# Order of the last pipeline steps of an attention and expert kernel: the first normalisation and y ahead of later reciprocals, z's copy sooner, one expert output per step moved to the step's end

## The chip, the cores and the metric

The kernel runs on one core of a Trainium2 chip. The metric is device time in microseconds (us). Five engines work side by side, each through its own list of instructions in program order, and they meet only at semaphores: TensorE (PE; its weight loads are shown as PEld), VectorE (DVE), ScalarE (ACT), GpSimd (POOL), and SyncE (SP), which issues the transfers. An engine whose next instruction waits for a semaphore stands still, and so does everything behind that instruction on that engine.

## The reference

Eight entries of 128 tokens with 128 features. Cut to what matters:

```python
x = x + attn(cond(x))                       # 16 heads of 64, after a small gated mixture
# then, per entry:
x3 = x2 + relu(x2 @ W1 + b1) @ W2 + b2      # adapter chosen by the entry's language
u  = norm(x3) * gamma + beta                # the first normalisation
y  = norm(u) * ln1_w
u2 = u + attention(y @ c_attn) @ c_proj     # causal, 16 heads of 8
z  = norm(u2) * ln2_w
# router: softmax(z @ router_w), the two best of 8 experts, weights scaled to sum 1
out = x2 + u2 + sum_e weight_e(z) * gelu(z @ w1_e) @ w2_e      # e over the 8 experts, F = 256
```

All eight experts are computed for all tokens; the weights of the experts not picked are zero.

## The kernel before

**Pipeline.** The program is one software pipeline of 14 steps (numbers 0 to 13), in which each entry passes through stages. In step s the stages work on these entries (`at_step`): `a` = s-2 is in the adapter, the first normalisation, y and the projection to q, k, v; `n2` = s-4 is in the scores and exponentials of the second attention; `c2` = s-5 is in the product of its probabilities with v; `r` = s-6 is in z and the router. Entries with a number over 7 don't exist, so that stages fall away at the end. Steps from 9 on (`late_from`) are written by functions of their own, `late_step`, one on each of PE, ACT and DVE. This case is about them. Step 9 is the last with an entry in stage `a` (entry 7), with n2 = 5, c2 = 4, r = 3. Step 10 has n2 = 6, c2 = 5, r = 4; step 11 has n2 = 7, c2 = 6, r = 5; step 12 has c2 = 7, r = 6; step 13 has r = 7.

**The second attention.** Its 16 heads are taken in four groups of four, g = 0 to 3; "(6,2)" below is group 2 of entry 6. For each group PE computes the scores (L731, L733), DVE the negated row maximum (`rowmax`, L1231), ACT four exponentials with their row sums (`exponentials`, L1020), DVE the reciprocal of the sums (`inverse`, L1236), POOL multiplies by it (`normalise`, L444, 1.04 us each), PE transposes the result (L663), ACT copies it to SBUF (L1030), PE multiplies with v (L744). Scores use two PSUM banks in turn, so that scores of group m wait until the exponentials of group m-2 are done. At the end of a step PE already makes group 0 of the next step (`first_of_next`).

**Entry a.** After the adapter DVE makes x3 and its variance (`adapter_sum`). POOL computes 1/sqrt of it (`power`, L449). DVE applies it (`first_norm`: L1258, L1339, L1340, and the variance of u, L1253 to L1255); POOL does a second `power`; DVE makes y (`y_out`: L1258 and L1348); PE transposes y (L709); DVE copies it (`y_copies`, L1357); PE projects (L714 to L716); DVE copies q, k and v (`qkv_copies`, L1363, L1367). POOL splits q and k into three bf16 pieces each (`split`, L456 to L460), and SP packs them by transfers through DRAM (L377 to L387), for which the scores of that entry, two steps later, wait.

**z.** PE transposes z into bank 7 (`z_transpose`, L762), but only when DVE has copied `oT2` (L1408), the attention output of the next entry, out of that bank; `oT2` waits for the last product with v of the step. DVE copies the transposed z to `zT` (L1418). With entry 3, 5 or 7 a group of two entries is complete: PE makes the router's logits (L767), DVE takes their maximum away (`router_shift`, L1271 to L1274) and marks the two best (`router_picks`), POOL raises e to them (`router_exp`, L466), DVE forms the weights in the next step (`router_weights`, L1298 to L1301).

**Experts.** The work is cut into 32 units: unit k is expert k mod 8 on the two entries of group k // 8. Its input product (`moe_in`, L789, "chunk k"), its gelu on ACT (L1049), its output product (`moe_out`, L809, "unit k") and the addition to `acc` on DVE (`moe_add`, L1313, two instructions) are placed by two tables, `chunks_at` and `units_at`, by step and place: 0 to 3 behind the groups of the attention, then "w", "a", "b", "c", "d" at the end of a step. Exponentials and gelu need different tables of ACT, and each change of table takes 1.28 us on ACT. Chunk n waits for gelu n-2, chunk 9 also for the addition of unit 7; unit k waits for its gelu and, from k = 10 on, for the addition of unit k-2. Chunk 8, the first of the second group, waits for the `zT` of entry 3; chunk 16 for that of entry 5.

## Time and profile before

| | |
|---|---|
| time, median of 3 runs (lowest, highest) | 342.88 us (342.8, 343.68) |
| the profiled execution: its own time, its span | 346.04 us, 344.1 us |
| mean granted clock of TensorE | 0.985 of full speed |
| PE busy | 320.3 us, 93% of the span |
| PEld busy | 249.5 us, 72% |
| DVE busy | 194.9 us, 57% |
| ACT busy | 191.9 us, 56% |
| POOL busy | 125.0 us, 36% |
| chain that ended last | PE 73%, DVE 10%, ACT 7%, issue 6%, DMA 2% |

The span runs from the first to the last instruction of the profiled execution; its own time is 1.94 us longer, and lies 3.16 us over the median of the other runs. Busy shares are means over the whole span. The chain that ended last is followed back from the last instruction, at each step to what released it. The late steps stand in the last quarter of the span: step 9 from about 262 us, step 10 from 282.5, step 11 from 296.3, step 12 from 310.8, step 13 from about 325. A duration that the view gives for a matmul overlaps the next one, so the distance between starts is the pace.

### The profile page before, as it was taken

What the parts mean: (1) busy time and instruction counts of PE and PEld (TensorE: products, weight loads), DVE (VectorE), ACT (ScalarE), POOL (GpSimd) and SP (SyncE); (2) the same over time, 40 slices, a digit from 0 to 9 for tenths busy, and PEclk for the clock granted to TensorE, in tenths of its full rate; (3) what the DMA queues carried; (4) which work ended last, traced back from release to release, by engine and by line L of the source; (5) the groups of instructions that cost most, each with busy time, mean ns of one, the idle gap of its engine ahead of it and who ended that gap; (6) DMA issues with size and microseconds to landing.
All of it is one profiled execution on the core that took longest, in us unless ns stands there. A gap on an engine that the chain in (4) does not pass through costs nothing.

```text
span 344.1 us, 7573 instructions
## 1 busy us (share of the span) xinstructions
PE 320.3 (93%) x2524; PEld 249.5 (72%) x2524; DVE 194.9 (57%) x623; ACT 191.9 (56%) x688; POOL 125.0 (36%) x177
## 2 busy tenths in 40 slices
PE   8999999989999999998999999799899789889996
PEld 6457955764788877776677776568698678678886
DVE  1812235523334494958658686686776867464662
ACT  2221123154673747478597685895867729884132
POOL 3100200001322245446646455657444555244130
PEclk9999999999999999999999999989999969999999
DMA  4997570530006611414051130320402315000000
GB/s 131 298 341 220 160 236 1 141 84 0 2 0 224 128 29 50 85 60 82 24 107 28 49 74 23 92 51 28 91 2 64 54 44 89 0 18 0 4 14 17
DMA packets 51298, 27.05 MB, mean 79 GB/s; under 512 B 26428, under 2 KB 47804, under 8 KB 51132
## 3 DMA queue, kind: packets, MB, share of 16 engines
q1 hardware_dynamic: 50828, 26.49, 29.2%
q8 instruction: 21, 0.34, 0.4%
q14 instruction: 17, 0.14, 0.2%
q10 hardware_dynamic: 432, 0.08, 0.1%
HBM read 21.97 MB, written 3.67 MB: 75 GB/s over the span
## 4 chain that ended last, share of the span: by engine, by line
PE 73%; DVE 10%; ACT 7%; issue 6%; DMA 2%; SPq 1%; DVEq 0%; ACTq 0%
PE bank L627 8%; PE bank L663 7%; PE bank L809 6%; PE bank L563 6%; PE pair L645 5%; PE bank L687 5%; PE bank L577 4%; PE bank L539 4%; PE pair L789 4%; PE bank L789 4%; PE bank L543 3%; PE bank L630 3%; PE bank L678 2%; ACT ew L1020 2%; PE bank L744 2%
## 5 line engine op out<-in xcount | busy, mean ns | idle before, releaser
L444 POOL TENSOR_TENSOR prob<-prob,rinv 128x512 f32<-128x512 f32 x32 | 33.3, 1042 | 88.4 <-DVE rinv L1236 88.3
L1020 ACT ACTIVATE prob<-pair,negmax 128x128 f32<-128x128 f32 x128 | 45.0, 364 | 12.6 <-DVE negmax L1227 12.5
L1030 ACT ACTIVATE probT<-bank 128x512 f32<-128x512 f32 x60 | 36.2, 603 | 7.8 <-PE bank L663 7.6
L1227 DVE TENSOR_REDUCE negmax<-pair 128x2 f32<-128x256 f32 x64 | 24.2, 419 | 26.6 <-PE pair L645 26.4
L809 PE MATMUL bank<-hid_all,xTw 128*128 128x128 f32 x256 | 34.6, 279 | 0.0
L809 PEld LDWEIGHTS bank<-hid_all,xTw 128*128 128x128 f32 x256 | 31.7, 191 | 2.5 <-issue 1.5
L1020 ACT ACTIVATION_READ_ACCUMULATOR prob<-pair,negmax 128x1 f32 x128 | 26.0, 203 | 0.0
L1313 DVE SCALAR_TENSOR_TENSOR sT<-bank,wtok,sT 128x128 f32<-128x128 f32 x64 | 19.5, 345 | 11.3 <-PE bank L809 11.0
L1138 DVE TENSOR_SCALAR hid_all<-bank 128x512 f32<-128x512 f32 x15 | 10.4, 691 | 24.7 <-PE bank L543 12.8
L1043 ACT ACTIVATE v<-bank 128x512 f32<-128x512 f32 x16 | 9.6, 602 | 26.4 <-PE bank L630 26.4
L1231 DVE TENSOR_REDUCE negmax<-bank 128x4 f32<-128x512 f32 x24 | 16.6, 691 | 12.8 <-PE bank L733 12.6
L444 POOL TENSOR_TENSOR ew<-ew,rinv 128x512 f32<-128x512 f32 x16 | 16.7, 1044 | 18.8 <-DVE rinv L1236 18.8
L645 PE MATMUL pair<-k,q 64*128 64x128 f32 x256 | 22.9, 297 | 0.7 <-ACT prob L1020 0.7
L1049 ACT ACTIVATE xTw<-pair 128x512 f32<-128x512 f32 x18 | 10.8, 597 | 22.4 <-PE pair L789 20.1
L449 POOL TENSOR_TENSOR rstd<-veps,minus_half 128x1 f32<-128x1 f32 x24 | 13.2, 552 | 26.5 <-DVE veps L1255 26.5
L645 PEld LDWEIGHTS pair<-k,q 64*128 64x128 f32 x256 | 16.8, 186 | 8.1 <-issue 5.6
L563 PE MATMUL bank<-hid_all,sw 128*128 128x512 f32 x48 | 21.6, 592 | 0.0
L789 PE MATMUL pair<-sT,hid_all 128*128 128x256 f32 x72 | 19.5, 400 | 2.2 <-DVE sT L1418 1.3
L444 POOL TENSOR_TENSOR sw<-sw,rinv 128x512 f32<-128x512 f32 x16 | 16.6, 1042 | 12.8 <-DVE rinv L1236 12.8
L663 PE MATMUL bank<-ident,prob 128*128 128x128 f32 x112 | 17.7, 281 | 2.1 <-issue 2.1
L630 PE MATMUL bank<-wv_s,cT 128*128 128x512 f32 x32 | 17.1, 615 | 2.0 <-ACT v L1043 1.6
L678 PE MATMUL bank<-probT,v 128*64 128x128 f32 x256 | 18.4, 288 | 0.0
(190 smaller groups left out, 742.8 us busy)
## 6 DMA issues: line engine op xcount, KB each, us to landing
ew<-in_L_cond_expert_wi SPq DMA_DIRECT2D x8, 512.0 KB, 3.9
ew<-in_L_cond_expert_wo SPq DMA_DIRECT2D x8, 512.0 KB, 5.2
k_dram<-pieces SPq DMA_DIRECT2D x24, 96.0 KB, 1.7
ew<-q_dram SPq DMA_DIRECT2D x24, 96.0 KB
ew<-k_dram SPq DMA_DIRECT2D x24, 96.0 KB
hid_all<-in_L_ffn_w SPq DMA_DIRECT2D x1, 1024.0 KB, 4.8
ew<-edge SPq DMA_DIRECT2D x4, 224.0 KB
sw<-in_L_cond_share_wi SPq DMA_DIRECT2D x3, 256.0 KB, 4.6
```

Of the source, the lines that this page charges most:

```text
L444: g.tensor_tensor(part, part, rinv[t][b % 2][:, heads].unsqueeze(2).broadcast_to([P, HG, P]), ALU.mult).then_inc(norm_done[t], 1)
L563: last = mm(shared_bank(si)[:, :], swo[:, i, c, :], hid[n % 8][:, :], start=(c == 0), stop=(c == FC - 1))
L627: last = mm(b_proj[:, c * P:(c + 1) * P], w[:, ch * P:(ch + 1) * P], cT[:, b, :], start=True, stop=True)
L630: last = mm(b_proj[:, :], cT[:, b, :], wv_s[:, half * 512:(half + 1) * 512], start=True, stop=True)
L645: last = mm(pair[:, odd, c * P:(c + 1) * P], q1[b % 2][rows, ch, :], k1[b % 2][rows, ch, :], start=True, stop=True)
L663: last = nc.tensor.transpose(probT_bank(t, m)[:, h * P:(h + 1) * P], prob[t][b % 2][:, g * HG + h, :], ident[:, :])
L678: last = mm(b_out1[odd * DH1:(odd + 1) * DH1, (ch % 4) * P:(ch % 4 + 1) * P], v1[b % 2][:, head * DH1:(head + 1) * DH1], probT[0][m % 4][: ...
L789: last = mm(hidden_moe(n)[:, c * GM * P:(c + 1) * GM * P], mw1[:, (e * MC + c) * P:(e * MC + c + 1) * P], zT[:, g * GM:(g + 1) * GM, :], s ...
L809: last = mm(moe_bank(k)[:, bb * P:(bb + 1) * P], hM[k % 4][:, (c * GM + bb) * P:(c * GM + bb + 1) * P], mw2[:, e * MC + c, :], start=(c == ...
L1020: last = a_(prob[t][b % 2][:, head, :], shown, ACT.Exp, bias=negmax[t][b % 2][:, head:head + 1], accum_out=rowsum[t][b % 2][:, head:head + 1])
L1030: a_(probT[t][m % held][:, :, :], probT_bank(t, m)[:, :], ACT.Copy).then_inc(pT_done[t], 1)
L1227: v.tensor_reduce(largest.rearrange("p (c o) -> p o c", o=2)[:, o, :], half_score[:, o, :].rearrange("p (c k) -> p c k", c=2), AX.X, ALU.m ...
```

## The change

Only the order changes; nothing is added or left out, and every instruction has the operands that it had. Only steps 9 to 11 are touched: for steps 12 and 13 the new text of `late_step` gives the same order as before.

- `units_at`: units 7, 11 and 15, the fourth of steps 9, 10 and 11, move to the new place "b", behind z's transpose (in step 10 also behind chunk 13).
- PE's `late_step`: y's transpose goes ahead of the router's logits, and both go ahead of the chunk of place "c" (chunk 8 or 16; in step 10 chunk 14).
- DVE's `late_step`: the addition of the second unit of a step goes ahead of row maximum 2; the first normalisation goes ahead of row maximum 3 and of reciprocal 1; `oT2`, y and z's copy follow directly; reciprocals 1 to 3 and the third unit's addition go behind z's copy (where no entry is in stage `a`, in steps 10 and 11, reciprocal 1 stays where it was); y's copy goes ahead of `router_shift`, and the row maximum for the next step behind it.

```diff
-                    (B + 1, 0): (4,), (B + 1, 1): (5,), (B + 1, 2): (6,), (B + 1, 3): (7,),
-                    (B + 2, 0): (8,), (B + 2, 1): (9,), (B + 2, 2): (10,), (B + 2, 3): (11,),
-                    (B + 3, 0): (12,), (B + 3, 1): (13,), (B + 3, 2): (14,), (B + 3, "w"): (15,),
+                    (B + 1, 0): (4,), (B + 1, 1): (5,), (B + 1, 2): (6,), (B + 1, "b"): (7,),
+                    (B + 2, 0): (8,), (B + 2, 1): (9,), (B + 2, 2): (10,), (B + 2, "b"): (11,),
+                    (B + 3, 0): (12,), (B + 3, 1): (13,), (B + 3, 2): (14,), (B + 3, "b"): (15,),
...
                 moe(step, "b")
-                moe(step, "c")
+                if a is not None:
+                    y_transpose(a)
                 if r is not None and r % GM == GM - 1:
                     router(r // GM)
-                if a is not None:
-                    y_transpose(a)
+                moe(step, "c")
+                if a is not None:
                     project2(a)
...
                     inverse(1, n2, 0)
-                    rowmax(1, n2, 2)
                 moe_adds(step, 1)
                 if n2 is not None:
+                    rowmax(1, n2, 2)
+                if a is not None:
+                    first_norm(a)
+                elif n2 is not None:
                     inverse(1, n2, 1)
+                if n2 is not None:
                     rowmax(1, n2, 3)
-                if a is not None:
-                    first_norm(a)
-                moe_adds(step, 2)
-                if n2 is not None:
-                    inverse(1, n2, 2)
+                if step >= B + 4:
+                    moe_adds(step, 2)
                 if c2 is not None:
                     dve.wait_ge(pv_done[1], NG * (c2 + 1))
                     v.tensor_copy(oT2[:, :], b_out2[:, 0:P]).then_inc(oT2_done, 1)
-                moe_adds(step, 3)
-                if c2 == B - 1:
-                    second_norm(c2)
-                moe_adds(step, "w")
-                moe_adds(step, "a")
-                if n2 is not None:
-                    inverse(1, n2, 3)
+                if a is not None:
+                    y_out(a)
+                if step >= B + 4:
+                    moe_adds(step, 3)
+                    if c2 == B - 1:
+                        second_norm(c2)
+                    moe_adds(step, "w")
+                    moe_adds(step, "a")
                 if r is not None:
                     dve.wait_ge(zT_psum, r + 1)
                     v.tensor_copy(zT[:, r, :], b_out2[:, 256:384]).then_inc(zT_done, 1)
-                if a is not None:
-                    y_out(a)
+                if a is not None and n2 is not None:
+                    inverse(1, n2, 1)
+                if step < B + 4:
+                    moe_adds(step, 2)
+                if n2 is not None:
+                    inverse(1, n2, 2)
+                if step < B + 4:
+                    moe_adds(step, 3)
+                if n2 is not None:
+                    inverse(1, n2, 3)
+                moe_adds(step, "b")
+                if a is not None:
+                    y_copies(a)
+                if r is not None and r % GM == GM - 1:
+                    router_shift(r // GM)
                 if next_n2 is not None:
                     rowmax(1, next_n2, 0)
-                moe_adds(step, "b")
                 moe_adds(step, "c")
-                if r is not None and r % GM == GM - 1:
-                    router_shift(r // GM)
-                if a is not None:
-                    y_copies(a)
+                if a is not None:
                     qkv_copies(a)
```

How the lists read where it counts. First DVE in step 9, between reciprocal 0 and the first normalisation, before; `negmax1_1` and `rinv1_1` are the row maxima and reciprocals of entry 5, `sT<-bank0` or `bank6` the addition of an expert unit:

```order
L1236 RECIPROCAL rinv1_1<-rowsum1_1 128x4
L1231 TENSOR_REDUCE negmax1_1<-pair 128x4
L1313 SCALAR_TENSOR_TENSOR sT<-bank6,wtok,sT 128x128 x2
L1236 RECIPROCAL rinv1_1<-rowsum1_1 128x4
L1231 TENSOR_REDUCE negmax1_1<-bank4 128x4
L1258 TENSOR_SCALAR eT<-eT,mv,rstd 128x128
```

The same stretch now (line numbers are larger by one):

```order
L1237 RECIPROCAL rinv1_1<-rowsum1_1 128x4
L1314 SCALAR_TENSOR_TENSOR sT<-bank6,wtok,sT 128x128 x2
L1232 TENSOR_REDUCE negmax1_1<-pair 128x4
L1259 TENSOR_SCALAR eT<-eT,mv,rstd 128x128
L1340 TENSOR_TENSOR eT<-eT,agam1 128x128
```

The normalisation stood behind a reciprocal and row maximum 3, and now stands directly behind row maximum 2. Next DVE in step 9 from the end of the variance of u to y, before; `oT2` is the attention output, `sT<-bank7` z's copy, `ln1_bc` marks the product that ends y:

```order
L1255 TENSOR_SCALAR veps<-mv 128x1
L1313 SCALAR_TENSOR_TENSOR sT<-bank0,wtok,sT 128x128 x2
L1236 RECIPROCAL rinv1_1<-rowsum1_1 128x4
L1408 COPY oT2<-bank7 128x128
L1313 SCALAR_TENSOR_TENSOR sT<-bank6,wtok,sT 128x128 x2
L1236 RECIPROCAL rinv1_1<-rowsum1_1 128x4
L1418 COPY sT<-bank7 128x128
L1258 TENSOR_SCALAR eT<-sT,mv,rstd 128x128
L1348 TENSOR_TENSOR eT<-eT,ln1_bc 128x128
```

And now, down to y's copy:

```order
L1256 TENSOR_SCALAR veps<-mv 128x1
L1232 TENSOR_REDUCE negmax1_1<-bank4 128x4
L1410 COPY oT2<-bank7 128x128
L1259 TENSOR_SCALAR eT<-sT,mv,rstd 128x128
L1349 TENSOR_TENSOR eT<-eT,ln1_bc 128x128
L1421 COPY sT<-bank7 128x128
L1237 RECIPROCAL rinv1_1<-rowsum1_1 128x4
L1314 SCALAR_TENSOR_TENSOR sT<-bank0,wtok,sT 128x128 x2
L1237 RECIPROCAL rinv1_1<-rowsum1_1 128x4 x2
L1314 SCALAR_TENSOR_TENSOR sT<-bank6,wtok,sT 128x128 x2
L1358 COPY yT<-bank1 128x128
```

Between the variance of u and the `oT2` copy one row maximum is left; y follows at once, and three reciprocals and two additions stand behind z's copy. Last, PE at the end of step 9; L809 is unit 7, L762 z's transpose, L709 y's, L767 the router, L789 chunk 8, L714 the head of the projection:

```order
+L663 MATMUL bank5<-ident,sw 128x128 x4
+L731 MATMUL pair<-ew0 128x128 x4
+L733 MATMUL pair<-causal,ident_bf 128x4x72
+L762 MATMUL bank7<-ident,eT 128x128
 L809 MATMUL bank6<-hid_all,xTw 128x128 x4
-L663 MATMUL bank5<-ident,sw 128x128 x4
-L731 MATMUL pair<-ew0 128x128 x4
-L733 MATMUL pair<-causal,ident_bf 128x4x72
-L762 MATMUL bank7<-ident,eT 128x128
-L789 MATMUL pair<-sT,hid_all 128x256 x2
+L709 MATMUL bank1<-ident,eT 128x128
 L767 MATMUL bank7<-rw_s,sT 128x8 x2
```

Unit 7 now lies between z's transpose and what needs z's copy. In step 10 unit 11 lies between chunks 13 and 14, in step 11 unit 15 between z's transpose and the router.

## Rows read from the trace of the kernel before

**Rows 1.** A stretch: us, busy per engine, granted clock (0.52), DMA share, GB/s
```profile
276.40:281.80 5.40, 5.34 (x17) 4.71 (x18) 3.30 (x15) 0.60 (x1) 2.97 (x6) 0.52 0.01 2
```
**Rows 2.** Timeline, PE, step 9: start, us, instruction, idle before and its releaser
```profile
272.18 0.30 PE L762 MATMUL bank<-ident,eT 128*128 128x128 f32 x1 [0.87 <-DVE oT L1408]
272.87 1.13 PE L789 MATMUL pair<-sT,hid_all 128*128 128x256 f32 x4 [0.39 <-DVE sT L1418]
...
275.07 0.47 PE L709 MATMUL bank<-ident,eT 128*128 128x128 f32 x1 [0.73 <-DVE eT L1348]
276.46 0.77 PE L714 MATMUL bank<-yT,ca_s 128*128 128x128 f32 x2 [0.92 <-DVE yT L1357]
...
282.52 0.60 PE L663 MATMUL bank<-ident,sw 128*128 128x128 f32 x4
```
**Rows 3.** Timeline, DVE, step 9
```profile
267.23 0.69 DVE L1231 TENSOR_REDUCE negmax<-pair 128x4 f32<-128x512 f32 x1 [0.90 <-PE pair L733]
...
268.90 0.69 DVE L1231 TENSOR_REDUCE negmax<-bank 128x4 f32<-128x512 f32 x1 [0.38 <-PE bank L733]
269.51 0.34 DVE L1258 TENSOR_SCALAR eT<-eT,mv,rstd 128x128 f32<-128x128 f32 x1
...
271.16 0.61 DVE L1313 SCALAR_TENSOR_TENSOR sT<-bank,wtok,sT 128x128 f32<-128x128 f32 x2
...
271.77 0.26 DVE L1408 COPY oT<-bank 128x128 f32<-128x128 f32 x1
...
272.73 1.23 DVE L1258 TENSOR_SCALAR eT<-sT,mv,rstd 128x128 f32<-128x128 f32 x1
273.98 1.03 DVE L1348 TENSOR_TENSOR eT<-eT,ln_bc 128x128 f32<-128x128 f32 x1
...
278.12 0.42 DVE L1363 COPY qk<-bank 128x256 f32<-128x256 f32 x1 [1.81 <-PE bank L716]
```
**Rows 4.** Timeline, POOL, end of step 9
```profile
271.83 3.04 POOL L444 TENSOR_TENSOR sw<-sw,rinv 128x512 f32<-128x512 f32 x3
278.61 0.40 POOL L456 CAST pieces<-qk 128x256 bf16<-128x256 f32 x1 [3.74 <-DVE qk L1363]
...
282.25 2.92 POOL L466 TENSOR_TENSOR r_c<-euler,r_a 128x16 f32<-128x16 f32 x1
```
**Rows 5.** One line's instructions: duration in ns, least/median/most
```profile
L1353 DVE TENSOR_TENSOR eT<-eT,ln_bc x8: 291/292/293, 201.0 to 325.1; 128x128 f32<-128x128 f32 x8
```
**Rows 6.** Chain that ended last, in order of time: start, pace, what
```profile
258.34 0.86 PE pair L789 x4
...
267.63 0.89 PE bank L809 x8
```
**Rows 7.** Timeline, ACT, steps 9 to 11
```profile
280.25 0.60 ACT L1049 ACTIVATE xTw<-bank 128x512 f32<-128x512 f32 x1 [5.62 <-PE bank L789]
...
288.84 0.42 ACT L1020 ACTIVATE ew<-pair,negmax 128x128 f32<-128x128 f32 x1
...
307.38 0.60 ACT L1049 ACTIVATE xTw<-pair 128x512 f32<-128x512 f32 x1
```
**Rows 8.** Timeline, DVE, step 10
```profile
285.20 0.18 DVE L1298 TENSOR_TENSOR wtok<-r_c,oh 128x16 f32<-128x16 f32 x1 [0.35 <-POOL r_c L466]
...
287.24 0.69 DVE L1231 TENSOR_REDUCE negmax<-pair 128x4 f32<-128x512 f32 x1 [0.40 <-PE pair L733]
```
**Rows 9.** Stretch in which the last loads of entry 7's q and k end
```profile
289.50:290.00 0.50, 0.50 (x11) 0.37 (x4) 0.50 (x2) 0.50 (x5) 0.34 (x1) 1.00 0.66 118
```
**Rows 10.** Timeline, PE, steps 10 and 11
```profile
291.06 0.39 PE L731 MATMUL pair<-ew 128*128 128x128 bf16 x4
...
294.25 1.13 PE L789 MATMUL pair<-sT,hid_all 128*128 128x256 f32 x4 [0.84 <-ACT xTw L1049]
...
306.02 1.13 PE L789 MATMUL pair<-sT,hid_all 128*128 128x256 f32 x4 [0.95 <-DVE sT L1418]
...
309.02 1.03 PE L789 MATMUL pair<-sT,hid_all 128*128 128x256 f32 x4
```

More of the change, by code:

```diff
@@ L1395, in late_step @@
                     inverse(1, n2, 0)
-                    rowmax(1, n2, 2)
                 moe_adds(step, 1)
                 if n2 is not None:
-                    inverse(1, n2, 1)
-                    rowmax(1, n2, 3)
+                    rowmax(1, n2, 2)
                 if a is not None:
                     first_norm(a)
-                moe_adds(step, 2)
+                elif n2 is not None:
+                    inverse(1, n2, 1)
                 if n2 is not None:
-                    inverse(1, n2, 2)
+                    rowmax(1, n2, 3)
+                if step >= B + 4:
+                    moe_adds(step, 2)
                 if c2 is not None:
@@ L1418, in late_step @@
                     v.tensor_copy(zT[:, r, :], b_out2[:, 256:384]).then_inc(zT_done, 1)
+                if a is not None and n2 is not None:
+                    inverse(1, n2, 1)
+                if step < B + 4:
[7 more added lines that the diff above has]
+                moe_adds(step, "b")
                 if a is not None:
-                    y_out(a)
+                    y_copies(a)
+                if r is not None and r % GM == GM - 1:
+                    router_shift(r // GM)
                 if next_n2 is not None:
                     rowmax(1, next_n2, 0)
-                moe_adds(step, "b")
                 moe_adds(step, "c")
-                if r is not None and r % GM == GM - 1:
-                    router_shift(r // GM)
                 if a is not None:
-                    y_copies(a)
                     qkv_copies(a)
```

## The prediction

> **What bounds the kernel now.** I read first the page: PE is busy 93% of the span and carries 73% of the chain that ended last, so that only PE's idle time, its clock, or a wait that ends on PE can be won. The busy time in stretches then shows where the clock is low: in the 5.4 us from 276.4 the granted clock is 0.52, close to the lower of the two levels (1.2 of 2.4 GHz), while PE is busy for nearly all of it [rows 1]. The timelines of PE and DVE explain why. At the end of step 9 PE stands still four times within 5 us, for 0.87, 0.39, 0.73 and 0.92 us, and each time for DVE: for the `oT2` copy, z's copy, y, and y's copy [rows 2]. PE had run without such gaps up to there; directly behind them it runs at the lower clock, until shortly before step 10 begins at 282.52. So step 9 loses twice: idle PE, and then 6 us at about half pace. Steps 10 and 11 are bound differently. There ACT works back to back (exponentials, a table load, gelu), and PE waits 0.84 us for a gelu in step 10 [rows 10].
>
> DVE is late in step 9 not because it is full but because of its order. The row maximum of (5,2) waits 0.90 us for PE, that of (5,3) 0.38 us [rows 3], and the first normalisation and everything to y stand behind them. And y itself is slow: its two instructions take 1.23 and 1.03 us [rows 3], lying exactly beside POOL's three normalisations in a row, 271.83 to 274.87 [rows 4]. The same form of `tensor_tensor` takes 0.29 us in all eight cases of z [rows 5], and the same form as the first takes 0.34 at 269.51 [rows 3].
>
> **Step 9, DVE.** The addition of unit 5 (0.61 us, as the one at 271.16) fits in the 0.90 us of idle before the row maximum at 267.23, so that this row maximum begins about 0.2 us later than before, and the first normalisation at 268.0 instead of 269.51: 1.5 us sooner. It takes 1.65 us to the next start (269.51 to 271.16) and ends at 269.7. Row maximum 3 follows, 0.8 us later than its old start at 268.90, until 270.3; then `oT2` at 270.3 instead of 271.77. POOL's `power` for y needs about 0.6 us after 269.7 and is done as `oT2` ends. So y starts at 270.5, and now POOL is idle, because its normalisations wait for the reciprocals behind z's copy: I count 0.34 + 0.29 us instead of 2.26. y is done at 271.15 instead of 275.0. From both sides: if something still holds the shared path, y costs up to 1.23 + 1.03 us, and the gain shrinks by 1.6.
>
> What this delays: the exponentials of (5,3) wait 0.8 us for their row maximum. ACT has 5.62 us of idle before the gelu at 280.25 [rows 7], so it costs nothing. Reciprocals 1 to 3 come at 271.3 to 272.1, and POOL's three normalisations (3.04 us) run from 271.5 to 274.6, still before PE transposes their results in step 10.
>
> **Step 9, PE.** z's transpose needs the `oT2` copy plus the same 0.15 us as before (271.77 + 0.26 to 272.18): 270.7, 1.5 us sooner. Unit 7, moved behind it, runs at a pace of 0.89 us [rows 6] to 271.7 and covers both z's copy (271.1 to 271.4) and y. y's transpose and the router follow without a wait (about 0.1 and 0.35 us), then chunk 8, 0.86 us [rows 6], to 273.1. On DVE z's copy, the reciprocals and two additions (0.6 each, the second waiting for unit 7's end at 271.9) lead to y's copy at 272.65 to 272.9, plus 0.15: the projection starts at 273.1 on either path, instead of 276.46. That is 3.35 us of idle and reordering gone. From there to step 10 stand three products for q, k, v, the output product and three chunks: 4 x 0.22 (a quarter of a chunk each) + 3 x 0.86 = 3.5 us at full clock, against 282.52 - 276.46 = 6.05 now. I take the full clock, because the four gaps that came before the drop shrink to one of about 0.3 us. That gives another 2.55 us. Step 10 begins on PE and ACT 5.9 us sooner.
>
> **Step 10.** Not all of it arrives. The copy of q and k starts now at 278.12 [rows 3]; after the change it follows the projection (end 273.9) and the row maximum for step 10, at 274.2 to 274.6. POOL's split starts when both this and its normalisations are done, at 274.7 instead of 278.61: 3.9 us sooner [rows 4]. Behind it on POOL stands `router_exp` (2.92 us, 282.25 now), which ends at 281.25 instead of 285.17, and DVE's `router_weights` (285.20 now) wait for it [rows 8]. Behind these on DVE stand the addition of unit 8, reciprocal 0, now also the addition of unit 9, and only then row maximum (6,2): 281.3 + 0.85 (four small instructions) + 0.6 + 0.1 + 0.55 + 0.69 = 284.1. The exponentials of (6,2) start there instead of at 288.84 [rows 7]: 4.75 us sooner. So 1.15 of the 5.9 us are given back. The wait is for POOL, whose queue is split, power, `acc`, `router_exp`.
>
> Moving unit 11 gives nothing: PE waits 0.84 us in front of chunk 14 for the first gelu after the table load [rows 10]; the unit leaves a place before that wait and fills it, and the wait's end is set by ACT. z's copy in step 10 now holds reciprocals 2 and 3 of entry 6 back by about 2 us; POOL needs 2.1 us for these, and PE asks for them only in step 11. The loads of entry 7's q and k end at about 289.9 [rows 9], and PE wants them at 291.06 [rows 10]. They come 3.9 us sooner with the split and are wanted 4.75 us sooner, so of 1.15 us of margin 0.3 is left; with unit 11 gone from in front of these scores PE may stand for 0.3 us there, which the wait before chunk 14 absorbs. If they land 1 us late, it costs about 0.7.
>
> **Step 11.** PE waits 0.95 us for z's copy before chunk 16 (306.02) [rows 10]. After the change unit 15 covers that copy, chunk 16 runs first, and chunk 18 (309.02) waits only for the gelu of chunk 16, which can't start before ACT's table load is over at 307.38 [rows 7]; it ends at 308.0. So chunk 18 starts at 308.05 instead of 309.02: 0.95 us. Bounds for this place: 0 if the router's copy on DVE is late, 1.3 if ACT were free. Steps 12 and 13 have the old order and PE fills them, so the sum arrives.
>
> **Sum:** 4.75 + 0.95 = 5.7 us. The profiled execution (346.04 us, span 344.1) becomes 340.3 and its span 338.4; the median of the runs, 3.16 us below the profiled execution, becomes 342.88 - 5.7 = 337.2 us.
>
> **A rule that speaks against part of this.** POOL's normalisations now run beside other work of DVE, 271.5 to 274.6. Among it is one instruction with both operands in SBUF, `router_shift`'s subtraction (L1274), at about 273.3; the product that ends y, of that kind too, lasted until POOL's multiplication beside it ended [rows 3, 4]. The subtraction is then held until 273.6 (0.2 us late, which I take), or, if it comes just after that, until 274.6; the q and k copy, the split and all of POOL's queue are then 1.0 us later, and the sum is 4.7 us. The Trainium skill states this as a rule ("SBUF — State Buffer", section Who interferes with whom): DVE and GpSimd share a pair of ports under an exclusive lock for whole instructions, a DVE instruction with two SBUF inputs contends with a GpSimd one that reads SBUF, and a reduction never does. By that rule y gets cheap, row maxima and copies out of PSUM are safe, and the subtraction alone can be caught; the rows of y agree.
>
> **Rivals.**
> 1. *The lock catches the router's subtraction* (above): 338.2 us. For it: y's rows. Against it: the start at 273.3 lies in the middle of an instruction of POOL's, not at its beginning. 0.15.
> 2. *The clock falls all the same.* PE still has short waits in step 9, and in step 10 it waits for unit 8's addition. Then only 3.35 us come out of step 9, and POOL's queue is 3.3 us sooner; with step 11 the gain is 4.3: 338.6 us. Against it: a single gap of 0.84 or 0.95 us did not lower the clock in steps 10 and 11. 0.1.
> 3. *Several terms are late*: entry 7's loads, or y's chain by the 1.6 us above; gain 2 to 4, about 340 us. 0.07.
> 4. *No change*: the wait for DVE moves from y to another copy and ends at the same time. The order now puts two waits of DVE (`oT2`, z's copy) ahead of work that others need. Against it: `oT2`'s wait for PE's values was over long before 271.77. 342.9 us, 0.04.
> 5. *Slower*: the late row maxima on DVE. In steps 10 and 11 ACT is full, and the addition before row maximum 2 costs 0.6 us in each if nothing covers it: 342.88 + 1.2 = 344.1 us. It decides only if step 10's start doesn't come forward, that is if the q and k copy stays at 278, over 3 us later than I work out. Before row maximum (6,2) DVE waits 0.40 us for PE [rows 8], and the addition fits there but for 0.2. 0.04.
>
> **How the numbers follow.** The forecast as worked out has 0.6, with its own range 336.4 to 338.0. With the rivals of 338.2 and 338.6 the range goes to 340.0; downward to 335.9, where step 10 gives nothing back (5.9 + 0.95 = 6.85 us). A measurement of this kernel can tell about 0.3% (1 us) from no change. Faster: all but rivals 4 and 5, 0.92; same 0.04; slower 0.04.
>
> **What the profile of the changed kernel would show.** Right: y's two instructions at 0.34 and 0.29 us; no gap over 0.5 us on PE between the last product with v of step 9 and step 10, and a granted clock of 1.00 there; unit 7 directly behind z's transpose; step 10's first transposes at about 276.7; DVE waiting for `router_exp` about 2 us instead of 0.35; the gelu of chunk 16 directly behind a table load. Wrong: y's instructions at over 1 us, a clock near 0.5 after 270, PE waiting for the loads of entry 7, or exponentials of (5,3), (6,2) or (6,3) that hold a gelu back.

## The result, and the profile after

The changed kernel takes 340.36 us (median of 19 runs, 339.73 to 342.85). The kernel before, measured beside it, takes 343.68 us (19 runs, 342.46 to 345.62). The ratio is 0.991, with a 95% interval of 0.989 to 0.993: the change wins 3.3 us, where 5.7 were forecast, and the time lies 0.36 us above the range.

The profiled execution of after also took 340.36 us, with a span of 338.6; that of before took 346.04, with a span of 344.1. So the two traces differ by 5.5 us of span and the medians only by 3.3. The page of after:

```profile
span 338.6 us, 7573 instructions
...
PE 315.8 (93%) x2524; PEld 245.7 (73%) x2524; DVE 193.0 (57%) x623; ACT 192.1 (57%) x688; POOL 125.0 (37%) x177
...
PEclk9999999999999999999999999999999999999999
...
PE 66%; DVE 11%; ACT 7%; issue 6%; DMA 4%; POOL 3%; SPq 2%; DVEq 0%; ACTq 0%
```
No slice has a granted clock under 90% (a 9 stands for that or more), and the mean of the execution is 1.00. PE's share of the chain that ended last fell from 73% to 66%; DMA, 2% before, and POOL, which did not stand in it, now carry 7% together. The timeline of PE at the end of step 9 (start, us, instruction, idle before it and its releaser) answers [rows 2]:

```profile
265.24 1.16 PE L809 MATMUL bank<-hid_all,xTw 128*128 128x128 f32 x8
...
270.12 0.38 PE L731 MATMUL pair<-ew 128*128 128x128 bf16 x4 [0.54 <-DMA ew<-k_dram]
270.34 0.29 PE L733 MATMUL pair<-causal,ident_bf 128*128 128x288 bf16 x1
270.46 0.27 PE L762 MATMUL bank<-ident,eT 128*128 128x128 f32 x1
270.57 1.06 PE L809 MATMUL bank<-hid_all,xTw 128*128 128x128 f32 x8
271.46 0.27 PE L709 MATMUL bank<-ident,eT 128*128 128x128 f32 x1
...
272.88 0.38 PE L714 MATMUL bank<-yT,ca_s 128*128 128x128 f32 x2
...
276.46 0.60 PE L663 MATMUL bank<-ident,sw 128*128 128x128 f32 x4
```
All four waits for DVE are gone; one of 0.54 us for the loads of entry 6 stands in their place. The first row is the last unit ahead of the changed stretch. In before the same eight products start at 265.69, so 0.45 us of the traces' difference arose ahead of everything that the change touches, and I take it off below ("net"). Step 10 starts at 276.46 instead of 282.52. The same stretch on DVE answers [rows 3]:

```profile
266.96 0.68 DVE L1232 TENSOR_REDUCE negmax<-pair 128x4 f32<-128x512 f32 x1
267.56 0.34 DVE L1259 TENSOR_SCALAR eT<-eT,mv,rstd 128x128 f32<-128x128 f32 x1
...
269.79 0.28 DVE L1410 COPY oT<-bank 128x128 f32<-128x128 f32 x1
269.99 0.34 DVE L1259 TENSOR_SCALAR eT<-sT,mv,rstd 128x128 f32<-128x128 f32 x1
270.37 0.29 DVE L1349 TENSOR_TENSOR eT<-eT,ln_bc 128x128 f32<-128x128 f32 x1
270.77 0.29 DVE L1421 COPY sT<-bank 128x128 f32<-128x128 f32 x1
...
272.87 0.42 DVE L1275 TENSOR_TENSOR r_a<-lg,r_m 128x16 f32<-128x16 f32 x1
...
273.82 0.41 DVE L1364 COPY qk<-bank 128x256 f32<-128x256 f32 x1
...
280.88 0.18 DVE L1299 TENSOR_TENSOR wtok<-r_c,oh 128x16 f32<-128x16 f32 x1 [1.36 <-POOL r_c L466]
...
282.95 0.68 DVE L1232 TENSOR_REDUCE negmax<-pair 128x4 f32<-128x512 f32 x1
```
y's two instructions take 0.34 and 0.29 us, the first normalisation stands ahead of row maximum 3, and in step 10 DVE now waits 1.36 us for `router_exp`. POOL's queue shows its reason, and answers [rows 4]:

```profile
271.22 3.04 POOL L444 TENSOR_TENSOR sw<-sw,rinv 128x512 f32<-128x512 f32 x3 [1.31 <-DVE rinv L1237]
274.29 0.40 POOL L456 CAST pieces<-qk 128x256 bf16<-128x256 f32 x1
...
277.94 2.92 POOL L466 TENSOR_TENSOR r_c<-euler,r_a 128x16 f32<-128x16 f32 x1
```
The normalisations lie behind y, and the split follows them without a gap. In steps 10 and 11 PE's timeline answers [rows 10], in the order scores (7,0), unit 11, chunk 14, and chunk 18 of step 11:

```profile
286.69 0.38 PE L731 MATMUL pair<-ew 128*128 128x128 bf16 x4 [1.66 <-ACT ew L1021]
...
288.88 1.05 PE L809 MATMUL bank<-hid_all,xTw 128*128 128x128 f32 x8
289.77 1.03 PE L789 MATMUL pair<-sT,hid_all 128*128 128x256 f32 x4
...
303.44 1.13 PE L789 MATMUL pair<-sT,hid_all 128*128 128x256 f32 x4 [0.18 <-ACT xTw L1050]
```
Chunk 14 no longer waits for a gelu, but 3 us earlier PE stands 1.66 us ahead of the scores (7,0). The view names ACT, whose last exponential ends at 286.5. What the scores wait for becomes plain from the stretches (us; busy on PE, PEld, DVE, ACT, POOL; clock; DMA share; GB/s):

```profile
285.50:286.00 0.50, 0.00 (x0) 0.00 (x0) 0.00 (x0) 0.50 (x5) 0.00 (x0) 1.00 0.09 10
286.00:286.50 0.50, 0.00 (x0) 0.00 (x0) 0.00 (x0) 0.50 (x5) 0.00 (x0) 1.00 0.07 19
286.50:287.00 0.50, 0.30 (x5) 0.34 (x6) 0.00 (x0) 0.50 (x2) 0.00 (x0) 1.00 0.00 0
```
The last packets on the DMA queues move in the half microsecond before these scores start, and no other engine than ACT works then. Another execution of the same kernel (e5, below) names the loads of entry 7's k outright.

### The profile page after: what moved, and what is told of

Read it like the earlier page. It is cut to its first block, busy times and chain, and to the rows that moved or that the text cites. A ratio compares the mean times of both kernels' runs of the same rounds, so it can differ in the third digit from the quotient of the medians.

```text
span 338.6 us, 7573 instructions
## 1 busy us (share of the span) xinstructions
PE 315.8 (93%) x2524; PEld 245.7 (73%) x2524; DVE 193.0 (57%) x623; ACT 192.1 (57%) x688; POOL 125.0 (37%) x177
## 4 chain that ended last, share of the span: by engine, by line
PE 66%; DVE 11%; ACT 7%; issue 6%; DMA 4%; POOL 3%; SPq 2%; DVEq 0%; ACTq 0%
PE bank L627 8%; PE bank L563 6%; PE bank L663 6%; PE bank L809 5%; PE pair L645 5%; PE bank L687 5%; PE bank L577 4%; PE bank L539 4%; PE bank L543 3%; PE bank L630 3%; PE pair L789 3%; PE bank L789 2%; ACT sw L1021 2%; PE bank L678 2%; ACT ew L1021 1%
## 5 line engine op out<-in xcount | busy, mean ns | idle before, releaser
L809 PE MATMUL bank<-hid_all,xTw 128*128 128x128 f32 x256 | 34.5, 279 | 0.5 <-DVE sT L1314 0.5
L809 PEld LDWEIGHTS bank<-hid_all,xTw 128*128 128x128 f32 x256 | 31.8, 191 | 3.0 <-issue 1.1
L789 PE MATMUL pair<-sT,hid_all 128*128 128x256 f32 x72 | 18.7, 387 | 0.2 <-ACT xTw L1050 0.2
L627 PE MATMUL bank<-cT,wk_s 128*128 128x128 f32 x128 | 18.3, 286 | 0.0
```

The source lines that it names most:

```text
L627: last = mm(b_proj[:, c * P:(c + 1) * P], w[:, ch * P:(ch + 1) * P], cT[:, b, :], start=True, stop=True)
L789: last = mm(hidden_moe(n)[:, c * GM * P:(c + 1) * GM * P], mw1[:, (e * MC + c) * P:(e * MC + c + 1) * P], zT[:, g * GM:(g + 1) * GM, :], s ...
L809: last = mm(moe_bank(k)[:, bb * P:(bb + 1) * P], hM[k % 4][:, (c * GM + bb) * P:(c * GM + bb + 1) * P], mw2[:, e * MC + c, :], start=(c == ...
```

## The experiments

The open question was where 2.4 us of the forecast went. Theory A: the profiled execution of before is slower than most of its executions, because the clock falls to a different extent in each, so that its clock term can't be taken from the median. Theory B: the clock falls in all of them alike, and the gain is lost elsewhere. Theory D, beside either: a part is lost at the loads of entry 7. The expectations below were fixed before each run.

**e1, the kernel before, unchanged.** No edit.

> The kernel before, unchanged, to see the clock and span of each of its runs. Theory A (the clock falls in step 9 only in some executions): the runs split into a group near 342.5 to 343.8 us with a mean granted clock of 0.995 to 1.00 and a smaller one near 345.2 to 346 us with about 0.985; the step from one group to the other is about 2.5 us, what 5.4 us at half clock cost. The profiled execution that the prediction was read from (346.04 us, 0.985) then belongs to the second group. Theory B (the clock falls in every run and the profiled one is merely 1 us slower all over): all runs show 0.985 and times and clocks are not related.

Measured: 344.89 us (343.2 to 346.52, 12 runs), ratio 1.001 [0.9985, 1.0038]. All 75 runs of before measured for these experiments, on three chips and e1's among them, ordered by the mean granted clock of the run:

| mean granted clock | runs of before | median us | least to most |
|---|---|---|---|
| 0.998 and over | 17 | 342.75 | 342.45 to 343.4 |
| about 0.995 | 20 | 344.76 | 343.37 to 344.92 |
| 0.99 and under | 38 | 346.0 | 344.99 to 346.52 |

The profiled execution of before (346.04 us, mean clock 0.985) belongs in the last row; the 342.88 from which I subtracted belongs, by its time, in the first. One program takes 342.5 or 346.5 us, and the time follows the clock. Theory B fell; theory A had two groups, and there are three. e1's own trace has nearly the same four waits of PE in step 9 (0.87, 0.39, 0.73, 1.06 us) and a shorter stretch at the lower clock:

```profile
276.20:279.50 3.30, 3.30 (x12) 3.03 (x13) 1.54 (x7) 0.00 (x0) 1.07 (x2) 0.51 0.00 0
```
The profile of before had 5.4 us of it [rows 1]. It also had a second stretch, far ahead of the change, in which e1 and after both have a clock of 1.00:

```profile
224.00:228.00 4.00, 4.00 (x43) 3.13 (x41) 3.61 (x12) 3.20 (x15) 1.05 (x1) 0.63 0.29 47
```
From the start of the projection to step 10 PE needs 6.06 us in before and 5.21 in e1 (276.20 to 281.41), against 3.58 in after, at full clock. So the low clock of step 9 cost 2.5 and 1.6 us in these two executions. The medians of their rows lie 3.2 and 2.0 us above the first row; what makes up the rest isn't shown.

**e2, before, with products in the gaps of step 9.**

```diff
+            def keep_warm(count, where):
+                for _ in range(count):
+                    mm(bank[where][:, 0:P], ident[:, :], ident[:, :], start=True, stop=True)
...
+                if a is not None:
+                    keep_warm(4, 2)
                 if r is not None:
                     z_transpose(r)
+                if a is not None:
+                    keep_warm(1, 2)
...
+                    pe.wait_ge(moe_acc, NE)
+                    keep_warm(3, 6)
                     y_transpose(a)
+                    keep_warm(4, 6)
                     project2(a)
```


> The kernel before with twelve extra 128x128 products of the identity on PE in the four gaps of step 9 (4 ahead of z's transpose, 1 behind it, 3 ahead of y's transpose, 4 ahead of the projection), into PSUM banks that nobody uses there. They order nothing and compute nothing that is used. Theory A: the granted clock is 1.00 at the end of step 9 in every run, the slow group vanishes, the fast runs of before stay as they are within 0.3 us: median 342.6 to 343.3 us, and a mean gain over before of 0.3 to 1.0 us, no more. Theory B: every run gets 2.5 us faster, median near 341 us.

Measured: 343.74 us (343.12 to 345.37, 12 runs), ratio 0.9968 [0.9944, 0.9993]. The stretch that ran at half pace in e1 now has a clock of 1.00:

```profile
276.20:279.50 3.30, 3.30 (x21) 2.77 (x20) 2.68 (x11) 1.22 (x3) 2.21 (x5) 1.00 0.01 2
```
None of the 12 runs has a mean clock of 0.99 or less. Useless products in the gaps won 1.5 us of the median, more than A gave and less than B gave. They are not free: at a mean clock of 0.998 and over, e2's eight runs have a median of 343.6, against 342.7 for four of before on that chip. It is shown that the low clock of step 9 follows these gaps. How much the full clock alone won is not: in e2's trace y's two instructions also took 0.34 + 1.01 us instead of 1.23 + 1.03.

**e3, after, with units 7, 11 and 15 back in their old places.**

```diff
-                    (B + 1, 0): (4,), (B + 1, 1): (5,), (B + 1, 2): (6,), (B + 1, "b"): (7,),
+                    (B + 1, 0): (4,), (B + 1, 1): (5,), (B + 1, 2): (6,), (B + 1, 3): (7,),
```
and likewise for 11 and 15, with DVE's additions. 

> The changed kernel with units 7, 11 and 15 back in their old places (7 and 11 behind group 3, 15 ahead of z's transpose), so that only the order on DVE and of y's transpose is new. By the working of the prediction: z's transpose comes 0.9 us later than in the changed kernel only if unit 7 ends after the oT2 copy, and unit 7 no longer covers z's copy; step 9 loses about 0.3 to 0.9 us against the changed kernel, step 11 about 0.3. Median 340.7 to 341.6 us, at most 1.2 us over the changed kernel. Rival (the moved units carry half of the gain): 342 us.

Measured: 340.18 us (339.94 to 340.29, 6 runs), ratio 0.987 [0.984, 0.990]. **e11** repeats it on another chip, beside **e12**, the changed kernel:

> The changed kernel with units 7, 11 and 15 in their old places, again, now in one call with the changed kernel itself. If the moved units carry something, it is slower than the changed kernel by 0.3 us or more; the first run of it (340.18 us on another chip) says the difference is under 0.4 us, in either direction.

> The changed kernel, unchanged, beside the three others of this call: 340.0 to 340.8 us; 0.9 to 1.8 us faster than the run with only y moved.

Measured: 340.11 us for e11 (339.91 to 340.2) and 340.42 for e12 (339.73 to 340.66), 6 runs each. The expectation of e3 (340.7 to 341.6) missed: the moved units carry nothing of the gain and may cost 0.3 us. PE's timeline in e3 shows why:

```profile
287.16 0.38 PE L731 MATMUL pair<-ew 128*128 128x128 bf16 x4 [0.71 <-ACT ew L1021]
...
289.49 1.13 PE L789 MATMUL pair<-sT,hid_all 128*128 128x256 f32 x4
```
With unit 11 in its old place PE asks for the scores (7,0) later, waits 0.71 instead of 1.66 us, and chunk 14 starts at 289.49 instead of 289.77, although e3's execution lies 0.23 us behind ahead of the change.

**e4, before, with only the units moved.**

```diff
-                    (B + 1, 0): (4,), (B + 1, 1): (5,), (B + 1, 2): (6,), (B + 1, 3): (7,),
+                    (B + 1, 0): (4,), (B + 1, 1): (5,), (B + 1, 2): (6,), (B + 1, "b"): (7,),
```
and likewise for 11 and 15. 

> The kernel before with only units 7, 11 and 15 moved to place b; the order of DVE and of y's transpose is the old one. By the working of the prediction: DVE's late y still ends step 9, so that step 9 gains nothing beyond a covered gap of 0.39 us, but one more thing stands between z's transpose and chunk 8; step 10 gains nothing (ACT), step 11 up to 0.95 us. Median 342.0 to 343.3 us. Rival: 341 us, if the moved units carry half of the gain.

Measured: 345.48 us (343.61 to 346.39, 12 runs), ratio 1.001 [0.9987, 1.0037]. No gain, and over the expected range: PE waits 1.20, 0.43 and 1.57 us for the same copies of DVE. Its three runs at a mean clock of 0.998 and over took 344.85 to 345.27 us, against 342.59 to 342.74 for before on that chip, so that with DVE's old order the moved units cost about 2.3 us at full clock. From chunk 14 (294.20) to chunk 18 (308.86) e4's trace needs 14.66 us, before 14.77, and e3 13.78 (289.49 to 303.27): what step 11 wins comes from DVE's order and not from unit 15.

**e5, the changed kernel again, and e6, with POOL's reciprocals ahead of y.**

```diff
+                if a is not None and n2 is not None:
+                    inverse(1, n2, 1)
+                    inverse(1, n2, 2)
                 if a is not None:
                     y_out(a)
...
-                if a is not None and n2 is not None:
-                    inverse(1, n2, 1)
...
-                if n2 is not None:
+                if n2 is not None and a is None:
                     inverse(1, n2, 2)
```


> The changed kernel, unchanged, on the chip of the next three and beside the kernel before. Theory A (the gain is the idle time of step 9, about 2.6 us, plus whatever the low clock cost in the run of before that it is compared with): the changed kernel stays at 340.0 to 340.6 us whatever the chip, its clock at 0.995 to 1.00; against runs of before with a granted clock of 1.00 it gains 2.4 to 2.9 us, against those with 0.989 to 0.99 it gains 5 to 6 us. Theory C (the gain depends on the chip, not on the clock): the difference to before is the same in all of its runs.

> The changed kernel, but in step 9 reciprocals 1 and 2 stand ahead of y again, so that POOL's multiplications run beside y's two instructions. Theory of the shared lock: the product that ends y takes 1.0 us or ends with POOL's multiplication instead of 0.29, z's copy and y's copy come 0.3 to 0.8 us later, and the time rises by 0 to 0.6 us over the changed kernel, since unit 7 covers part of it. Rival (y was slow before for another reason, such as the source of its data): both instructions stay at 0.34 and 0.29 us.

Measured: e5 340.57 us (339.73 to 341.08, 6 runs), e6 340.91 us (340.25 to 342.97, 6 runs). The runs of before at full clock beside them took 342.75 to 343.07: against those the change wins about 2.4 us. On e6's DVE y's product is slow again, and on its POOL three normalisations lie beside it:

```profile
270.16 0.32 DVE L1259 TENSOR_SCALAR eT<-sT,mv,rstd 128x128 f32<-128x128 f32 x1
270.51 1.01 DVE L1349 TENSOR_TENSOR eT<-eT,ln_bc 128x128 f32<-128x128 f32 x1
271.44 0.28 DVE L1424 COPY sT<-bank 128x128 f32<-128x128 f32 x1
...
270.26 3.19 POOL L444 TENSOR_TENSOR sw<-sw,rinv 128x512 f32<-128x512 f32 x3 [0.33 <-DVE rinv L1237]
```
The same instruction takes 0.29 us in after, where POOL's start only at 271.22. So what ran on POOL beside it made y slow, and not the source of its data. The Trainium skill ("SBUF — State Buffer", section Who interferes with whom) has the pair of ports that DVE and GpSimd share held for whole instructions; the trace agrees, with 1.01 us beside POOL's multiplication and 0.29 without. It costs 0.7 us in y. The median is 0.34 us higher, but this isn't clear of the noise: e6's three runs at full clock took 340.25 to 341.02, e5's six 339.73 to 341.08. Ahead of the scores (7,0), e5 shows what the trace of after left unclear:

```profile
287.35 0.38 PE L731 MATMUL pair<-ew 128*128 128x128 bf16 x4 [1.94 <-DMA ew<-k_dram]
```
In e6 this wait is 2.12 us, and the clock is 0.60 in the 4.2 us behind it (288.0 to 292.2); two of its six runs, at a mean clock of 0.995, took 342.8 and 342.97. So the changed order can still lose its clock there.

**e7, after, with the scores (7,0) behind unit 11 and row maximum 2 ahead of the addition.**

```diff
-                first_of_next(step)
+                hold = step == B + 2
+                first_of_next(step, scores_too=not hold)
...
                 moe(step, "b")
+                if hold:
+                    score2(at_step(step + 1)[4], 0)
...
-                moe_adds(step, 1)
-                if n2 is not None:
+                if a is None and n2 is not None:
                     rowmax(1, n2, 2)
+                moe_adds(step, 1)
                 if a is not None:
+                    rowmax(1, n2, 2)
                     first_norm(a)
```


> The changed kernel with two edits in step 10: the scores of (7,0) move on PE from ahead of chunk 12 to behind unit 11, and the addition of unit 9 goes behind row maximum (6,2) again (in step 11 likewise unit 13). Theory D (after the change step 10 is held by the loads of entry 7's q and k, which arrive 1 us later than worked out, and by 0.5 us of the addition): PE no longer waits in front of these scores, chunk 14 starts at the first gelu, and the kernel is 0.7 to 1.3 us faster than the changed one, near 339.2 us. Rival: ACT is the bound anyway, less than 0.3 us.

Measured: 339.29 us (339.09 to 339.57, 6 runs), ratio 0.984 [0.981, 0.988], 1.3 us faster than e5 on the same chip. In PE's timeline the scores wait for nothing, and chunk 14 comes 1.1 us sooner than in after:

```profile
287.70 0.39 PE L731 MATMUL pair<-ew 128*128 128x128 bf16 x4
...
288.69 1.13 PE L789 MATMUL pair<-sT,hid_all 128*128 128x256 f32 x4 [0.48 <-ACT xTw L1053]
```
Theory D holds. The two edits were made together, so the share of each isn't measured apart. The traces give an estimate: the first gelu behind the table load starts at 288.04 instead of 288.37, which is the most that the row maximum can have brought to chunk 14, so that about 0.7 us of the 1.1 belong to the scores.

**e8, e7 with `router_exp` ahead of `power` and `acc` on POOL, and `router_weights` ahead of z on DVE.**

```diff
+                early = step == late_from
+                if early:
+                    router_exp(r // GM)
                 if c2 is not None:
...
-                if r is not None and r % GM == GM - 1:
+                if r is not None and r % GM == GM - 1 and not early:
                     router_exp(r // GM)
...
+                first = step == late_from + 1
+                if first:
+                    router_weights(weights_at[step])
+                    moe_adds(step, 0)
                 if r is not None and r < B - 1:
                     z_out(r)
-                if step in weights_at:
-                    router_weights(weights_at[step])
-                moe_adds(step, 0)
+                if not first:
+                    if step in weights_at:
+                        router_weights(weights_at[step])
+                    moe_adds(step, 0)
```


> The kernel of the run before it (late scores of (7,0), addition behind the row maximum), and besides POOL raises e to the router's logits at the end of step 9 ahead of the 1/sqrt of z and of acc's start, and DVE in step 10 forms the router's weights ahead of z. Theory E (1.1 us of step 9's gain is given back because POOL's router_exp is late): DVE's wait for it shrinks from 1.36 us by 0.9, the exponentials of (6,2) follow those of (6,1) without a gap, and the kernel is another 0.3 to 0.9 us faster, near 338.6 us. Rival: the gap is covered, no further gain.

Measured: 338.87 us (338.82 to 339.13, 6 runs), ratio 0.983 [0.979, 0.987], all at full clock. DVE's `router_weights` start 1.1 us sooner than in e7:

```profile
279.87 0.17 DVE L1305 TENSOR_TENSOR wtok<-r_c,oh 128x16 f32<-128x16 f32 x1 [1.25 <-POOL r_c L466]
```
but only 0.4 us arrive. The wait itself hardly shrank (1.37 us in e7), since DVE now asks for the result sooner too; the exponentials of (6,2) follow those of (6,1) without a gap, as expected. This version beats both kernels.

**e9, before, with only the first normalisation moved ahead.**

```diff
                 moe_adds(step, 1)
+                if a is not None:
+                    first_norm(a)
...
                     rowmax(1, n2, 3)
-                if a is not None:
-                    first_norm(a)
```


> The kernel before with one edit in step 9 on DVE: the first normalisation goes ahead of reciprocal 1 and row maximum 3, and nothing else moves. Theory (what counts is which work stands in front of oT2 and y, and its sum is the same here): oT2, z's copy and y come within 0.2 us of before, y still lies beside POOL's multiplications and takes over 2 us, no gain: within 0.5 us of before in its own runs of the same clock. Rival (the start of POOL's 1/sqrt was what y waited for): 1 us or more faster.

Measured: 343.6 us (342.49 to 345.69, 12 runs), ratio 0.997 [0.994, 1.001]. Its runs at full clock (median 342.67) equal those of before on that chip (342.73); only fewer fall to 0.99 (3 of 12, against 12 of 23). In its trace (mean clock 0.995) y did not take over 2 us, as expected, but 1.21 + 0.29, and was done at 273.67 instead of 275.01. That nothing of this shows at full clock leaves it open whether y was as slow in the full-clock runs of before as in its profile.

**e10, before, with `oT2` and y moved ahead, but z's copy left behind the additions.**

```diff
-                moe_adds(step, 2)
-                if n2 is not None:
-                    inverse(1, n2, 2)
+                if a is None:
+                    moe_adds(step, 2)
+                    if n2 is not None:
+                        inverse(1, n2, 2)
...
+                if a is not None:
+                    y_out(a)
+                    moe_adds(step, 2)
+                    if n2 is not None:
+                        inverse(1, n2, 2)
                 moe_adds(step, 3)
...
                     v.tensor_copy(zT[:, r, :], b_out2[:, 256:384]).then_inc(zT_done, 1)
-                if a is not None:
-                    y_out(a)
```


> The kernel before with one edit in step 9 on DVE: the oT2 copy and y go directly behind the variance of u, ahead of the additions of units 6 and 7 and of reciprocal 2; the normalisation, reciprocal 1 and row maximum 3 stay. Theory: z's transpose comes 0.5 us sooner; y starts at about 272.0 when POOL's 1/sqrt is done, beside one multiplication only, and ends near 273.0 instead of 275.0, so that PE starts the projection 1.6 to 2 us sooner; of that 1 us is lost at the loads of step 10. Runs at full clock near 341.2 to 342.0 us, less low clock than in the kernel before, median 341.3 to 342.5.

Measured: 346.71 us (346.41 to 348.18, 12 runs), ratio 1.007 [1.004, 1.010], slower where every theory expected faster. On DVE y is done at 272.8, but z's copy comes only at 274.00, and PE waits for that:

```profile
274.32 1.13 PE L789 MATMUL pair<-sT,hid_all 128*128 128x256 f32 x4 [2.94 <-DVE sT L1424]
...
278.89 1.91 PE L789 MATMUL bank<-sT,hid_all 128*128 128x256 f32 x4
```
In the trace the clock falls directly behind this wait (a chunk of 1.03 us takes 1.91), and all 12 runs have a mean clock of 0.99 or less. PE's order is the old one here: chunk 8, which needs z's copy, stands ahead of y's transpose, so that PE can't use the early y. An early y with z's copy behind the additions is a loss; whether y and z's copy together would do without the early normalisation or PE's new order was not run.

## Why the prediction missed

**The step that failed: "the median of the runs, 3.16 us below the profiled execution, becomes 342.88 - 5.7 = 337.2 us".** The 5.7 us hold 2.55 us for the clock, read from an execution in which the clock had fallen. The runs of the median 342.88 had hardly lost any: by their times two of the three belong in the table's first row (their clocks are not known), and the 19 runs beside the changed kernel have a median of 343.68. What a run did not lose the change can't give back. The prediction names the 3.16 us and passes over what they mean. Against its own profiled execution the forecast was near: 340.3 forecast, 340.36 measured, though 0.45 us of that arose ahead of the change, so that from step 9 on it is 5.1 against 5.7.

**The second miss: the loads of entry 7.** "If they land 1 us late, it costs about 0.7" was given as an aside and became the case. The margin of 1.15 us was read from a load end of 289.9, but in before packets still move after that:

```profile
290.00:290.50 0.50, 0.50 (x7) 0.50 (x6) 0.44 (x3) 0.50 (x5) 0.00 (x0) 1.00 0.06 15
```
They end at about 290.2. And the 0.3 us of margin that the prediction had left did not count that unit 11 (0.89 us) leaves its place in front of the scores: by its own figures PE waits 0.6 us there, and not 0.3. In after the split started 4.3 us sooner (278.61 to 274.29), the loads ended at about 286.5, some 3.7 us sooner, and PE was there at 285.03, 6.0 us sooner. Why the loads took about 0.6 us longer behind the split isn't known. Chunk 14 came 4.48 - 0.45 = 4.0 us sooner instead of 4.75: about 0.7 us lost.

**Both together close the account.** At full clock the forecast's terms are 5.7 - 2.55 = 3.15 us; less 0.7 they are 2.45. The full-clock runs of before have a median of 342.75, so 340.3 was to be expected; the 26 full-clock runs of the changed kernel, among 31, have 340.48. This account is worked out; no trace of before at full clock exists, and how fast y ran in those runs isn't known. The nearest is e2's trace, the order of before with PE's gaps filled and a clock of 1.00 in step 9, which lies 0.20 us behind after ahead of the change. Its chunks 14 and 18:

```profile
291.36 1.13 PE L789 MATMUL pair<-sT,hid_all 128*128 128x256 f32 x4
...
306.12 1.03 PE L789 MATMUL pair<-sT,hid_all 128*128 128x256 f32 x4
```
Against it after wins 1.4 us net up to chunk 14 (289.77), where the account has 4.75 - 2.55 - 0.7 = 1.5, and 1.1 from there to chunk 18 (303.44), where it has 0.95. That supports the account, though e2's y was quicker than before's, and its products cost something of their own. The rest up to the 3.3 us of the medians is that after seldom loses its clock, and before lost some of it in 58 of 75 runs.

Point by point:
- **y, 0.34 + 0.29 us beside an idle POOL:** right to the hundredth; e6 shows the other case.
- **The first normalisation 1.5 us sooner, `oT2` at 270.3:** 267.56 is 1.95 sooner (1.5 net of the 0.45), `oT2` came at 269.79. Right. e9 shows that this step alone wins nothing at full clock, and e10 that an early y alone, in PE's old order, loses 1.5 us of the median.
- **Step 9, no wait on PE, full clock:** 6.06 us sooner, 5.6 net, against 5.9. Right, except for 0.54 us of waiting for the loads of entry 6, which no step had.
- **The router's subtraction held until POOL's instruction ends:** 0.42 us against 0.17 unhindered in e2. I took 0.2 late; it was 0.25. Rival 1 did not come.
- **`router_exp` gives back about 1.15 us:** DVE waited 1.36 us instead of "about 2", but the exponentials of (6,2) started at 283.67: 5.17 - 0.45 = 4.7 against 4.75. Right.
- **Moving unit 11 gives nothing:** right by name, for another reason: its place now matters, and the new one is the worse: slightly so with DVE's new order (e3, e11), clearly with the old one (e4).
- **Step 11, 0.95 us:** from chunk 14 to chunk 18 the traces win 5.58 - 4.48 = 1.1 us. Right as a place. But e3 wins it without the moved unit, and e4 with the moved unit alone does not, so it is DVE's order and not unit 15.
- **Rivals:** rival 3 (about 340 us, chance 0.07) came nearest in time and named the true second cause, the loads; but these cost only 0.7 us, and the larger part of the miss is the base, so that its time is in part luck. Rival 2 (338.6) did not happen, since the clock stayed up. Missing was a rival in which the base is another one.

## What to carry to other kernels

A profile is one execution. Ahead of subtracting a clock term or a stall from a median, compare the profiled execution's time with the runs; if it stands 1% above them, the stall that you see is perhaps not in them, and the forecast is made once for each group. When several waits of one engine are undone, look at each next one in the chain, since half of the move can be worse than none (e10: y sooner, z's copy later, 1.5 us lost). And whatever comes sooner asks sooner for its loads: work that needs no transfer belongs ahead of the consumer of a late one (e7, 1.3 us).

## What the runs showed of the hardware

- One program lost the clock to a different extent from one execution to the next: 17, 20 and 38 of 75 runs at the three levels, up to 4 us apart. Two traces of it, with nearly the same four waits of PE, had 5.4 and 3.3 us at about half pace. A single wait can do it as well: the clock fell behind 2.94 us in e10's trace and behind 2.12 us in e6's, and did not behind 1.94 us in e5's.
- Whether DVE slips in between POOL's instructions is not settled by their order alone. In before [rows 3, 4] and in e2 y's first instruction starts 0.90 us behind the first of POOL's three normalisations; it took 1.23 us in before and 0.34 in e2, and the product behind it 1.03 and 1.01. In e9 it took 1.21 beside the last two of them, and the product, which starts when POOL is through (273.27), 0.29. These are the two timelines of DVE:

```profile
272.48 0.34 DVE L1269 TENSOR_SCALAR eT<-sT,mv,rstd 128x128 f32<-128x128 f32 x1
272.85 1.01 DVE L1359 TENSOR_TENSOR eT<-eT,ln_bc 128x128 f32<-128x128 f32 x1
```
```profile
272.14 1.21 DVE L1258 TENSOR_SCALAR eT<-sT,mv,rstd 128x128 f32<-128x128 f32 x1
273.38 0.29 DVE L1348 TENSOR_TENSOR eT<-eT,ln_bc 128x128 f32<-128x128 f32 x1
```
The first fence is e2, the second e9. A copy out of PSUM beside the same work of POOL took 0.28 us in e6 (271.44), and in after a maximum over SBUF (L1274, 272.67) took 0.17 us beside it: neither was held, so that reading SBUF is not by itself what holds an instruction.
